# Expert layer: layernorm moved inside by chunks, W1 and W2 split separately, routing by the eight largest

## The chip, the cores and the metric

One core of one Trainium2 chip. The metric is the time of one execution on the device, in microseconds (us). Engines are named as in the profile: PE is TensorE, DVE VectorE, ACT ScalarE, POOL GpSimd, SP the SyncE queue that issues every DMA of this kernel.

## The reference, cut to what matters

Two layers over 2048 tokens (2 x 1024) of 128 features: decay attention between two ternary feed-forward layers, then softmax attention between two expert layers. Only the expert layer is changed. It runs twice, with the same weights, and is in short:

```
n = (x - mean(x)) / sqrt(var(x) + 1e-5)
prob = softmax(n @ gW + gb)                 # 15 routed experts, 3 are kept
gate[e] = prob[e] if e is among the top 3, else 0
for e in 0..16:                             # the shared expert is cut in two halves (e = 0, 1; gate 1)
    h = gelu(n @ W1[e] + b1[e])             # 128 -> 256
    out += gate[e] * (h @ W2[e] + b2[e])    # 256 -> 128
x = x + 0.5 * n + 0.5 * out
```

## The kernel before

`program` runs six steps one after the other, each in a block of its own that all engines enter together. Expert layers are steps 3 and 5. In front of each stands `layernorm_phase` (L43 to L90), a block by itself: statistics of 16 token tiles on DVE, a square root on ACT, 16 normalizations, 16 transposes on PE, four copies to `xT` on ACT.

`expert_ffn_phase` (L1344) then works on four chunks of 512 tokens. An expert is eight units: chunk u // 2, half u % 2 of the 256 hidden features. For 32-bit accuracy every operand is held as a rounded part and a rest (`_hi`, `_lo`, both fp32r), and a product is three matmuls. Each engine has an order written out by hand, in unit numbers counted from 0 to 135:

- PE, slot u: `go_up(u)` (three matmuls, L1502 to L1504, into one of four `up` banks, after `gelu_done` of unit u - 4), then `go_down` of unit u - 6 (L1510 to L1512, into `acc`, after `lo_done` of that unit).
- ACT, slot u: gelu of unit u (L1578), then `h_hi` of unit u - 2 (L1565).
- DVE, slot u: `gated` of unit u - 1 (L1607, from expert 2 on, a product with that expert's row of gates), then `h_lo` of unit u - 3 (L1612). Both read two operands in SBUF.
- POOL: `split(e)` makes `w_hi` (L1474) and `w_lo` (L1476) of an expert from `raw`, 512 columns at once, W1 and W2 together. It waits until all downs of expert e - 2 are done, since its buffer is one of two.
- SP: `next_w` and `next_g` load the next raw weights and the next row of gates, in one program order.

Unit 0 of an expert waits for both halves of its split (`w_step`). Routing: PE forms all logits before the first up (L1483); DVE subtracts the maximum, ACT takes the exponential, DVE divides, makes 28 comparisons of each expert with the later and the earlier ones (L1630, `beats`, POOL clears it first), sums them to a rank (L1636) and sets `gates` (L1638). Before unit 12 (`TURN_AT`) PE turns the gates, ACT copies them to `gatesT`, and SP writes them to DRAM and loads each row back for all partitions. The gates' bias product (`add_bias`, L1526) stands at unit 20. `add_normed` (L1644) adds 0.5 n to x on DVE. `ternary_ffn_phase` has its own layernorm by chunks: `x_stats`, `combine`, `invert` on POOL (L251, L253: add and power) and `norm`.

## Time and profile before

| what | us |
|---|---|
| median of 3 runs | 1498.95 (1489.07 to 1499.38) |
| profiled execution, its own time | 1492.46 |
| its span, first to last instruction | 1490.7 |
| step 3 with its layernorm, 331.2 to 571.3 in the trace | 240 |
| step 5 with its layernorm, 1243.8 to 1484.9 | 241 |

The 1.8 us between own time and span lie outside the instructions. All positions below are us from the span's start.

### The profile page before, as it was taken

To read this page: it belongs to the slowest core of one execution; us is meant where nothing else is said; L and a number is where in the kernel's file an instruction comes from. 1 tells how busy PE (TensorE), PEld (TensorE's weight loads), DVE (VectorE), ACT (ScalarE), POOL (GpSimd) and SP (SyncE) were. 2 spreads that over 40 slices of the span, in tenths; PEclk is the share of its full clock that TensorE was granted. 3 is DMA by queue.
4 is the path that set the end of the run, shared out by engine and by line. 5 is a ranking of instruction groups with operands and counts; after the bars stand their busy time and mean duration, and the time that the engine had idled before them with its cause. 6 is when DMAs were issued, how large, how long until landed. Compare 5 with 4: busy or idle time off the path is not lost. (4 is left out here: it accounts for less than half of the span.)

```text
span 1490.7 us, 28720 instructions
## 1 busy us (share of the span) xinstructions
PE 1270.0 (85%) x9634; PEld 953.1 (64%) x9634; DVE 1053.3 (71%) x2098; ACT 816.3 (55%) x1679; POOL 401.8 (27%) x349
## 2 busy tenths in 40 slices
PE   3775589687999995799999999999999986899997
PEld 3632455475777773567777777777777765577776
DVE  4745668568799996566666666666666655799997
ACT  2434244255778883455455554555545553678886
POOL 1235434122222222422222232222232202022220
PEclk9988679797999996799999999999999996999999
DMA  4000000000233220000000000000000000123232
GB/s 139 1 0 0 0 2 2 1 1 22 110 106 106 106 99 8 4 3 5 5 2 6 0 7 0 7 0 7 0 7 0 1 4 15 75 97 114 106 106 64
DMA packets 18488, 49.89 MB, mean 33 GB/s; under 512 B 2514, under 2 KB 9042, under 8 KB 14418
## 3 DMA queue, kind: packets, MB, share of 16 engines
q1 hardware_dynamic: 18420, 49.01, 9.5%
q8 instruction: 40, 0.66, 0.2%
q14 instruction: 28, 0.23, 0.1%
HBM read 47.67 MB, written 1.33 MB: 33 GB/s over the span
## 5 line engine op out<-in xcount | busy, mean ns | idle before, releaser
L1228 ACT ACTIVATE layer_prob<-layer_score,layer_neg_max 128x1024 f32<-128x1024 f32 (+7 forms) x256 | 189.3, 742 | 272.9 <-DVE layer_neg_max L1290 158.9
L1578 ACT ACTIVATE layer_h<-layer_up,layer_raw 128x512 f32<-128x512 f32 x272 | 187.4, 690 | 86.1 <-PE layer_up L1504 70.2
L1205 DVE COPY layer_probT<-layer_turned 128x384 f32<-128x384 f32 (+1 forms) x192 | 93.3, 486 | 154.4 <-PE layer_turned L1137 153.3
L1607 DVE TENSOR_TENSOR layer_gated<-layer_h,layer_gate 128x512 f32<-128x512 f32 x240 | 191.6, 798 | 13.5 <-DMA layer_gate<-layer_gate_rows 9.2
L1137 PE MATMUL layer_turned<-ident,layer_prob 128*128 128x128 f32 x1152 | 177.1, 281 | 24.1 <-ACT layer_probT L1210 24.1
L1063 POOL TENSOR_TENSOR layer_by_sin<-layer_by_sin,rope 128x512 f32<-128x512 f32 x64 | 82.5, 1289 | 412.3 <-DVE layer_by_sin L1274 412.2
L1612 DVE TENSOR_TENSOR layer_h_lo<-layer_gated,layer_h_hi 128x512 fp32r<-128x512 f32 x240 | 190.9, 797 | 0.0
L1137 PEld LDWEIGHTS layer_turned<-ident,layer_prob 128*128 128x128 f32 x1152 | 125.6, 141 | 65.9 <-ACT layer_probT L1210 28.4
L1155 PE MATMUL layer_out<-layer_probT,layer_v 128*64 128x128 f32 x2304 | 154.0, 278 | 12.1 <-ACT layer_probT L1210 7.7
L1118 PE MATMUL layer_score<-layer_k,layer_q 64*128 64x512 f32 (+3 forms) x768 | 161.8, 526 | 2.2 <-ACT layer_prob L1228 2.2
L1565 ACT ACTIVATE layer_h_hi<-layer_gated 128x512 fp32r<-128x512 f32 x240 | 148.9, 622 | 0.0
L1290 DVE TENSOR_REDUCE layer_neg_max<-layer_score 128x1 f32<-128x1024 f32 (+3 forms) x128 | 124.6, 1014 | 31.0 <-PE layer_score L1123 31.0
L1155 PEld LDWEIGHTS layer_out<-layer_probT,layer_v 128*64 128x64 f32 x2304 | 123.7, 136 | 24.1 <-ACT layer_probT L1210 7.5
L1474 POOL TENSOR_TENSOR layer_w_hi<-layer_raw,layer_zeros 128x512 fp32r<-128x512 f32 x34 | 55.8, 1642 | 301.6 <-PE layer_acc L1512 301.6
L1502 PE MATMUL layer_up<-layer_n_hi,layer_w_hi 128*128 128x512 f32 x272 | 111.4, 410 | 26.7 <-POOL layer_w_lo L1476 26.2
L1510 PE MATMUL layer_acc<-layer_h_hi,layer_w_hi 128*128 128x512 f32 x272 | 108.3, 398 | 2.3 <-DVE layer_h_lo L1612 1.4
L1210 ACT ACTIVATE layer_probT<-layer_turned 128x512 f32<-128x512 f32 (+1 forms) x192 | 105.2, 548 | 8.5 <-PE layer_turned L1137 8.2
L1503 PE MATMUL layer_up<-layer_n_lo,layer_w_hi 128*128 128x512 f32 x272 | 107.4, 395 | 0.0
L1504 PE MATMUL layer_up<-layer_n_hi,layer_w_lo 128*128 128x512 f32 x272 | 107.3, 395 | 0.0
L1512 PE MATMUL layer_acc<-layer_h_hi,layer_w_lo 128*128 128x512 f32 x272 | 106.0, 390 | 0.0
L1511 PE MATMUL layer_acc<-layer_h_lo,layer_w_hi 128*128 128x512 f32 x272 | 105.9, 390 | 0.0
L1118 PEld LDWEIGHTS layer_score<-layer_k,layer_q 64*128 64x128 f32 x768 | 64.4, 188 | 57.5 <-issue 55.0
(227 smaller groups left out, 2346.7 us busy)
## 6 DMA issues: line engine op xcount, KB each, us to landing
layer_gate<-layer_gate_rows SPq DMA_DIRECT2D x30, 1024.0 KB, 4.6
layer_raw<-in_experts SPq DMA_DIRECT2D x34, 257.0 KB, 2.7
rope<-in_rope SPq DMA_DIRECT2D x1, 2048.0 KB, 8.1
layer_w_in<-in_attn_in SPq DMA_DIRECT2D x8, 128.0 KB, 2.0
out<-x SPq DMA_DIRECT2D x1, 1024.0 KB, 5.1
layer_w_in<-in_attn_in SPq DMA_DIRECT2D x8, 64.0 KB, 1.7
layer_w_out<-in_attn_out SPq DMA_DIRECT2D x8, 64.0 KB, 1.7
maa_w<-in_maa_w SPq DMA_DIRECT2D x1, 320.0 KB, 7.8
```

What stands on the lines that cost most here:

```text
L1118: pe.matmul(score[:, base + at:base + upto], q[OWN[head], b, P * i:P * i + P], k[OWN[head], b, at:upto], start=True, stop=(upto < cols), s ...
L1137: mm = pe.transpose(turned[:, z % 2, P * (kb - lo):P * (kb - lo) + P], prob[:, n % NPROB, head, P * kb:P * kb + P], s.ident[:, :])
L1155: pe.matmul(out[OWN[head], 0, :], v[:, TB * b + kb, OWN[head]], probT[:, n % NTURNED, head, P * kb:P * kb + P], start=(kb == 0), stop=(kb ...
L1228: act.activation(prob[:, n % NPROB, head, 0:P * (i + 1)], score[:, at:at + P * (i + 1)], ACT.Exp, bias=neg_max[:, n, head:head + 1], accum ...
L1290: dve.tensor_reduce(neg_max[:, n, head:head + 1], score[:, at:at + cols], AX_X, ALU.max, negate=True)\
L1502: pe.matmul(slot, w_hi[:, parity, cols], n_hi[:, k, :], start=True, stop=False)
L1503: pe.matmul(slot, w_hi[:, parity, cols], n_lo[:, k, :], start=False, stop=False)
L1510: pe.matmul(acc[:, k, :], w_hi[:, parity, cols], h_hi[:, u, :], start=first, stop=False, skip_group_check=True)
L1565: act.activation(h_hi[:, u, :], (h if shared(e) else gated)[:, u % RING, :], ACT.Copy).then_inc(hi_done, 1)
L1578: act.activation(h[:, u % RING, :], up[:, u % RING, :], ACT.Gelu, bias=raw[:, parity, u % 2:u % 2 + 1])\
L1607: dve.tensor_tensor(gated[:, u % RING, :], h[:, u % RING, :], gate[:, parity, 512 * (u // 2):512 * (u // 2) + 512], ALU.mult).then_inc(gat ...
L1612: dve.tensor_tensor(h_lo[:, u, :], (h if shared(e) else gated)[:, u % RING, :], h_hi[:, u, :].bitcast(F32), ALU.subtract).then_inc(lo_done, 1)
```

## The change

- `layernorm_phase` no longer stands in front of steps 3 and 5. DVE takes statistics and normalizes chunk by chunk inside the expert block; POOL makes 1/std by a power, and does `split` of expert 0 between chunk 0 and chunk 1. PE turns chunks 0 and 1 before the first up, chunk 2 behind up 1, chunk 3 behind up 3, into banks of `acc`. ACT rounds (`round_input`) and keeps (`keep_input`) each chunk between its gelus.
- Logits are formed per chunk (`route`) behind ups 3, 5, 6 and 7, each after `keep_input` of its chunk.
- Routing: 16 `max` (eight largest of 15, one per token tile), a memset that overwrites places 4 to 8 with -1, 16 `match_replace` that zero the three largest in a copy, and one subtraction for `gates`. The 28 comparisons, the rank and POOL's clearing of `beats` and `gatesT` go.
- `split` is four operations of 256 columns: W1 hi and lo as soon as all ups of expert e - 2 are done (`w1_step`), W2 hi and lo when its downs are done (`w2_step`). `go_up` waits for W1, `go_down` of unit 0 for W2.
- The raw weights of experts 0 and 1 are loaded in `load_phase` (two more DMAs on SP), and for step 5 at the end of step 3, into a `raw` that stays allocated.
- `next_g` waits for the gated products instead of `lo_done`; `add_bias` moves to unit 16 and uses 17 rows.
- The downs are fp32r in three products, before and after.

```diff
-NORMED_APART = (1, 3, 4, 5)
+NORMED_APART = (1, 4)
 def load_phase(nc, s, d):
+            for e in range(2):
+                sp.dma_start(s.raw[:, e, :], d["experts"][e, :, :]).then_inc(s.raw_loaded[e], 16)
             sp.wait_ge(loaded, 16 * 5)
 # POOL
+                for step, half, freed in ((w1_step, slice(0, F), up_done), (w2_step, slice(F, 2 * F), down_done)):
+                    if not known(e) or e >= 2:
+                        pool.wait_ge(freed, at - UNITS)
+                    pool.tensor_tensor(w_hi[:, parity, half], w[:, half], zeros[:, :], ALU.add).then_inc(step, 1)
+                    pool.wait_ge(step, e * 2 + 1)
+                    pool.tensor_tensor(w_lo[:, parity, half], w[:, half], w_hi[:, parity, half].bitcast(F32), ALU.subtract)\
+                        .then_inc(step, 1)
+            for c in range(NC):
+                invert(c)
+                if c == 0:
+                    split(0, 0, 0)
-            pool.memset(beats[:, :, :, :], 0.0).then_inc(zeroed, 1)
-            pool.memset(gatesT[:, :], 0.0).then_inc(zeroed, 1)
-                pool.wait_ge(down_done, at - UNITS)
-                pool.tensor_tensor(w_hi[:, parity, :], w, zeros[:, :], ALU.add).then_inc(w_step, 1)
 # PE
+                    if known(at) and at + u == 0:
+                        turn_input(0)
+                        turn_input(1)
                     go_up(e, at, u, parity)
-                    if known(at) and at + u == TURN_AT + 2 * RING:
+                    for stage, c in {1: ((turn_input, 2),), 3: ((route, 0), (turn_input, 3)), 5: ((route, 1),),
+                                     6: ((route, 2),), 7: ((route, 3),)}.get(at + u if known(at) else -1, ()):
+                        stage(c)
+                    if known(at) and at + u == TURN_AT + RING:
                         add_bias()
 # ACT
+                    for stage, c in {0: ((round_input, 1),), 1: ((keep_input, 0),), 2: ((round_input, 2),),
+                                     3: ((keep_input, 1),), 4: ((round_input, 3), (keep_input, 2)),
+                                     5: ((keep_input, 3),)}.get(at + u if known(at) else -1, ()):
+                        stage(c)
+                    if known(at) and at + u == 6:
+                        act.wait_ge(gate_step, 3)
+                        act.activation(prob[:, :, :], score[:, :, :], ACT.Exp).then_inc(exp_done, 1)
 # DVE, routing
+                    dve.max(top8[:, t, :], prob[:, t, :]).then_inc(compared, 1)
+                    dve.match_replace(rest[:, t, :], top8[:, t, :], prob[:, t, :], 0.0).then_inc(chosen, 1)
+                dve.memset(top8[:, :, TOP:8], -1.0).then_inc(compared, 1)
+                dve.tensor_tensor(gates[:, S:E, :].rearrange("p e t -> p t e"), prob[:, :, :], rest[:, :, :], ALU.subtract)\
+                        step = at + u - LO_LAG
+                        if step == 2:
+                            best_score()
+                        if step == 3:
                             softmax()
+                            best(range(NT))
+                        if step == 4:
+                            leave_three()
+                            choose(range(NT // 2))
+                        if step == 5:
+                            choose(range(NT // 2, NT))
+                            set_gates()
+                        if 6 <= step < 6 + NC:
+                            add_normed(step - 6)
 # DVE, before its loop
+            x_stats(0)
+            combine(0)
+            x_stats(1)
+            combine(1)
+            norm(0)
+            norm(1)
+            low_input(0)
+            x_stats(2)
+            combine(2)
+            low_input(1)
+            x_stats(3)
+            combine(3)
+            norm(2)
+            norm(3)
+            low_input(2)
+            low_input(3)
```

## Rows read from the trace of the kernel before

**Rows 1.** Windows of step 3: us, busy us of each engine, granted clock, DMA

```profile
core 0: us, PE busy (x) PEld busy (x) DVE busy (x) ACT busy (x) POOL busy (x), PEclk, DMA share, GB/s
331.19:341.70 10.51, 4.19 (x16) 2.84 (x16) 8.89 (x50) 4.05 (x7) 0.00 (x0) 0.68 0.00 1
341.70:349.50 7.80, 5.20 (x32) 5.12 (x32) 3.15 (x5) 4.42 (x7) 7.66 (x7) 0.63 0.22 69
392.54:548.85 156.31, 145.41 (x626) 116.40 (x625) 154.56 (x210) 125.72 (x209) 42.43 (x27) 1.00 0.32 109
```

**Rows 2.** Timeline, two experts of step 3: start, us, engine, line, operation, [idle <-releaser]

```profile
464.59 1.84 POOL L1474 TENSOR_TENSOR layer_w_hi<-layer_raw,layer_zeros 128x512 fp32r<-128x512 f32 x1 [8.66 <-PE layer_acc L1512]
465.20 1.78 DVE L1612 TENSOR_TENSOR layer_h_lo<-layer_gated,layer_h_hi 128x512 fp32r<-128x512 f32 x1
...
466.90 1.76 DVE L1607 TENSOR_TENSOR layer_gated<-layer_h,layer_gate 128x512 f32<-128x512 f32 x1
468.25 0.49 PE L1502 MATMUL layer_up<-layer_n_hi,layer_w_hi 128*128 128x512 f32 x1 [1.02 <-POOL layer_w_lo L1476]
468.58 0.68 DVE L1612 TENSOR_TENSOR layer_h_lo<-layer_gated,layer_h_hi 128x512 fp32r<-128x512 f32 x1
469.19 0.68 DVE L1607 TENSOR_TENSOR layer_gated<-layer_h,layer_gate 128x512 f32<-128x512 f32 x1
469.74 0.39 PE L1502 MATMUL layer_up<-layer_n_hi,layer_w_hi 128*128 128x512 f32 x1
471.10 0.39 PE L1502 MATMUL layer_up<-layer_n_hi,layer_w_hi 128*128 128x512 f32 x1
477.39 1.58 DVE L1612 TENSOR_TENSOR layer_h_lo<-layer_gated,layer_h_hi 128x512 fp32r<-128x512 f32 x1
```

**Rows 3.** POOL's splits by width: ns min/median/max of one, first and last start

```profile
L1474 POOL TENSOR_TENSOR layer_w_hi<-layer_raw,layer_zeros x34: 1090/1643/1837, 347.1 to 1462.5; 128x512 fp32r<-128x512 f32 x34
L1055 POOL TENSOR_TENSOR layer_w_hi<-layer_w_in,layer_zeros x8: 723/732/734, 584.3 to 1099.6; 128x256 fp32r<-128x256 f32 x8
```

**Rows 4.** Timeline: layernorm by chunks in the first ternary layer

```profile
23.64 0.36 DVE L338 BATCH_NORM_AGGREGATE layer_moments<-layer_stats 128x2 f32<-128x6 f32 x4
25.57 1.11 DVE L343 TENSOR_SCALAR normed<-x,layer_moments,layer_rstd 128x128 f32<-128x128 f32 x4 [0.54 <-POOL layer_rstd L253]
```

**Rows 5.** Timeline: start of both expert steps with their layernorm

```profile
331.19 3.19 DVE L60 BATCH_NORM_STATS2 norm_stats<-x 128x6 f32<-128x128 f32 x16 [1.25 <-PEq L1796]
334.30 1.15 DVE L63 BATCH_NORM_AGGREGATE norm_moments<-norm_stats 128x2 f32<-128x6 f32 x16
346.98 0.41 DVE L1671 TENSOR_TENSOR layer_score<-layer_up,gate_b 128x240 f32<-128x240 f32 x1 [3.90 <-PE layer_up L1483]
349.51 0.79 PE L1502 MATMUL layer_up<-layer_n_hi,layer_w_hi 128*128 128x512 f32 x1 [2.57 <-POOL layer_w_lo L1476]
...
1243.82 3.19 DVE L60 BATCH_NORM_STATS2 norm_stats<-x 128x6 f32<-128x128 f32 x16 [0.32 <-PEq L920]
```

**Rows 6.** Timeline: routing, the turn of the gates, the first gated product

```profile
354.45 1.89 DVE L1630 TENSOR_TENSOR layer_beats<-layer_prob 128x224 f32<-128x224 f32 x9
367.16 3.90 DVE L1636 TENSOR_REDUCE layer_rank<-layer_beats 128x240 f32<-128x3600 f32 x1
371.09 0.56 DVE L1638 SCALAR_TENSOR_TENSOR layer_gates<-layer_rank,layer_prob 128x240 f32<-128x240 f32 x1
374.69 0.48 PE L1502 MATMUL layer_up<-layer_n_hi,layer_w_hi 128*128 128x512 f32 x1
386.51 0.69 DVE L1607 TENSOR_TENSOR layer_gated<-layer_h,layer_gate 128x512 f32<-128x512 f32 x1 [4.81 <-DMA layer_gate<-layer_gate_rows]
1288.18 0.77 PE L1502 MATMUL layer_up<-layer_n_hi,layer_w_hi 128*128 128x512 f32 x1
```

**Rows 7.** Timeline: the last load issued, and DVE's first work behind it

```profile
12.47 0.44 SPq L113 DMA_DIRECT2D rest_holds_f<-in_rest_holds  x1
13.41 0.69 DVE L165 TENSOR_REDUCE tern_part<-w_fc 128x1 f32<-128x512 f32 x1 [10.40 <-PEq L93]
```

More of the change, by code:

```diff
@@ L1353, in expert_ffn_phase @@
     TURN_AT = 12
+    ROUNDED = UNITS
     UNROLLED = 3
-    COMPARISONS = [(e, later) for e in range(R) for later in (False, True) if (e < R - 1 if later else e > 0)]
     PAIRS = (E - UNROLLED - 2) // 2
@@ L1406, in all_experts, with x_turn, tiles @@
                 expert(e, e * UNITS, e % 2)
+        def x_turn(c):
+            return acc[:, c % (NC - 1), :]
+        def tiles(c):
+            return range(TPC * c, TPC * c + TPC)
         def shared(e):
@@ new lines, in invert, with expert @@
+            def invert(c):
+                at = slice(TPC * c, TPC * c + TPC)
+                pool.wait_ge(moments_done, TPC * (c + 1))
+                pool.tensor_scalar(var_eps[:, at], moments[:, at, 1], LN_EPS, None, ALU.add).then_inc(var_done, 1)
+                pool.wait_ge(var_done, c + 1)
+                pool.tensor_tensor(rstd[:, at], var_eps[:, at], power[:, :], ALU.pow).then_inc(rstd_done, 1)
+            def expert(e, at, parity):
+                if not (known(e) and e == 0):
+                    split(e, at, parity)
@@ L1480, in _ @@
+            pool.memset(power[:, :], -0.5).then_inc(zeroed, 1)
+            pool.memset(zeros[:, :], 0.0).then_inc(zeroed, 1)
+            pool.wait_ge(zeroed, 2)
+            for c in range(NC):
+                invert(c)
+                if c == 0:
+                    split(0, 0, 0)
+            pool.memset(gates[:, 0:S, :], 1.0).then_inc(zeroed, 1)
+            all_experts(pool, expert)
         @block.tensor
         def _(pe):
-            for t in range(NT):
-                mm = pe.matmul(logits[:, t, :], token_tile(s.xT, t), s.gate_w[:, :], start=True, stop=True)
@@ L1484, in _, with turn_input, route @@
-            mm.then_inc(logits_done, 1)
+            def turn_input(c):
+                if c == NC - 1:
+                    pe.wait_ge(n_split, 1)
+                    pe.wait_ge(xT_done, 1)
+                for t in tiles(c):
+                    pe.wait_ge(normed_done, t + 1)
+                    turn = pe.transpose(x_turn(c)[:, P * (t % TPC):P * (t % TPC) + P], s.normed[:, t, :], s.ident[:, :])
+                turn.then_inc(x_turned, 1)
+            def route(c):
+                pe.wait_ge(xT_done, c + 1)
+                for t in tiles(c):
+                    mm = pe.matmul(logits[:, t, :], token_tile(s.xT, t), s.gate_w[:, :], start=True, stop=True)
+                mm.then_inc(logits_done, 1)
```

163 lines of the change are left out of this document (87 added, 76 removed).

## The prediction

> **What bounds the kernel now.** I read the windows of step 3 first, then the timeline of one split of weights, then the step's start. From 392.54 to 548.85 lie 13 experts, so one takes 156.31 / 13 = 12.02 us; PE is busy 93% and DVE 99% at full granted clock [rows 1]. PE's own need is 8 units of 471.10 - 469.74 = 1.36 us, 10.88 us [rows 2]. The missing 1.1 us is one wait per expert, 1.02 us at unit 0 for `w_lo` [rows 2]. But DVE is close behind: two products per unit, 469.19 - 468.58 = 0.6 us apart (the 0.68 us of a record overlap by 0.08; I take 0.602), make 16 x 0.602 = 9.63 us per expert. To this come the stops while POOL splits: the two products that meet POOL's two operations take 1.78 and 1.76 us in one expert and 1.58 us each in the next, where 0.68 is usual [rows 2]. That is 2.18 and 1.80 us, 1.99 us per expert in the mean, so DVE needs 11.62 us and has only 0.40 us of slack. Who takes away PE's wait meets DVE next.
>
> POOL and DVE exclude each other here: the product that starts 0.6 us behind POOL's 1.84 us operation ends 0.55 us after it [rows 2]. The Trainium skill (SBUF — State Buffer, § Who interferes with whom) says the same as a rule: a DVE instruction with two SBUF inputs and a GpSimd instruction that reads SBUF block each other for the whole instruction. By that rule halving the width and doubling the count wins nothing on DVE, the row's finding; it speaks against expecting PE's 10.88 us.
>
> The start is a chain: in step 3 the layernorm runs 331.19 to 341.70 with PE at a clock of 0.68, then 7.80 us pass in which POOL clears and splits and PE forms logits, and the first up is at 349.51 [rows 1, 5]. Gates are ready at 371.09 + 0.56 = 371.65 and unit 12 starts at 374.69, which is 43.5 us after 331.19 [rows 5, 6]; in step 5 it is 1288.18 - 1243.82 = 44.4 us. The first gated product starts 386.51 - 374.69 = 11.8 us later, held by the gates' way through DRAM [rows 6]; that way is unchanged. From it on DVE is the chain to the end of the step.
>
> **The steady experts.** W1's split now needs only the ups of expert e - 2, and W2's is needed six units later, so both are ready several units early and PE's 1.02 us wait goes. What is late next is DVE: 9.63 us plus four stops. No row has a 256-column operation that DVE meets. The 512-wide operation takes 1.09 us alone [rows 3] and stops DVE for 0.90 us in its shorter form (1.58 - 0.68), 1.10 in its longer [rows 2]: 0.19 less than its own time, if the longer one is 1.29 alone. A 256-wide operation takes 0.73 us alone [rows 3]: a stop of 0.54. If it gained by the address as the 1.09 us form does (half of 0.19), it would be 0.63 and 0.44. So four stops cost 1.76 to 2.16 us; I take the middle, 1.96, as before the two forms alternated. An expert takes 9.63 + 1.96 = 11.59 us, 0.43 less than 12.02, and 0.23 to 0.63 between the ends. Experts 3 to 16 are 14 per step, 28 in all: 28 x 0.43 = 12.0 us saved (6.4 to 17.6). PE can run about two slots ahead of DVE (ring of four, downs six behind, rests three behind), 2.7 us, more than one pair of stops, so DVE isn't starved between them. I take 0.4 us per expert, 11.2 in all, for what is lost where it is. The earlier `next_g` only moves a load that nobody waits for in these stretches. The 17-row bias product costs PE the same; at unit 16 instead of 20 it falls into the 11.8 us in which DVE waits for the gates anyway.
>
> **The start, step by step** (T is us after the block's first DVE instruction). Statistics of four tiles take 4 x 3.19 / 16 = 0.8 us, their combining 0.36 [rows 4, 5]. From combining's end, 24.00, to `norm` at 25.57 1.6 us pass, POOL's add and power [rows 4]; so norm(0) runs at T 2.7 to 3.8. Now POOL does four operations of 0.63 to 0.73 us with 0.08 between, 2.9 to 3.2 us, before it inverts chunk 1: norm(1) starts at about 7.2 and ends at 8.3. `low_input(0)` stands behind norm(1) on DVE's queue, so nothing of chunk 0 is ready before 8.9, and the first up is at T 9, against 349.51 - 331.19 = 18.3: 9.3 us earlier. This gain isn't kept. Chunk 2's transposes stand behind up 1 and wait for norm(2) (statistics 3 and another 1.6 us on POOL lie before it): T 12.9. Then PE runs up 2, 3, the first quarter of the logits, chunk 3's turn, and so on to `route(3)` behind up 7. That is 5.20 us of logits [rows 1], 6 ups and 1 down of 0.68, two turns of 0.5 to 1, and a wait for chunk 3's rounding, keeping and the first rests, since `go_down(0)` needs all four chunks out of `acc`: logits complete at T 24.5 to 28, I take 25.5. Before it was 346.98 - 331.19 = 15.8. So the router begins 10 us later, and must be shorter by more than that.
>
> It is. Before, 346.98 to 371.65 is 24.7 us, with 28 comparisons, the rank of 3.90 us and rests, downs and the clearing between them. Nine comparisons of 1120 elements per partition take 1.89 us, which fits 1 element per ns and 0.07 us each; the 16 small combinings take 1.15 / 16 = 0.07 us each too [rows 5, 6]. `max` on 15 elements is then about 0.09 us, 16 of them 1.4; `match_replace`, if it is two instructions, 0.16 and 2.6. No row shows either; up to 0.15 and 0.25 us (the 0.15 of a single small combining's record is my upper end for one) they cost 2.4 and 4.0. After the logits: bias, maximum and subtraction 1.5; exponential 0.5; sum, reciprocal, product 1.1; maxima 1.4; a rest 0.6; memset 0.2; replacing 2.6; a rest 0.6; subtraction 0.5: 9.0, with hand-overs 9.5 us. Gates at T 35 (33.5 to 39). The page VectorE: DVE Perf Modes of the Trainium skill (§ Rules for kernel authors) advises to minimize the number of operations, which speaks against 32 narrow ones; here their elements weigh more than their number by the rows.
>
> `turn_gates` waits for gelu 11, which needs the rest of unit 7, two rests and an `add_normed` behind `set_gates`: unit 12 starts at gates + 3.4 (before + 3.0). That is T 38.4 (36.9 to 42.4), against 43.5: 5.1 us saved in step 3. In step 5 PE stays at the low clock longer (the first matmul of unit 12 takes 0.77 us there, 0.48 in step 3 [rows 6]); I take T 39.0 against 44.4: 5.4. Together 10.5 us (3 to 14).
>
> **The loads.** DVE's first work comes 0.5 us behind SP's last issue, and an issue takes 0.44 us and 0.04 between [rows 7]: two more delay all engines by 0.96 us. The loads themselves nobody waits for. At step 3's end SP issues the next two beside the last downs: nothing.
>
> **Sum.** 1492.46 - 11.2 - 10.5 + 1.0 = 1471.8 us on the profiled execution's own time. The runs shown spread from 1489.07 to 1499.38 with a median of 1498.95, 6.5 above the profiled one; the change is taken off either, and I put my number at 1474, a little above the profile's sum.
>
> **The rivals.**
> 1. POOL's halves hardly stop DVE, and PE becomes the bound at 10.88 us: 28 x 1.14 = 31.9 instead of 11.2, giving 1451. For it: an operation that meets a DVE idle moment costs nothing. Against it: DVE has no such moments when 99% busy. 10%.
> 2. The start gives nothing back: logits at T 28 and slow `max` and `match_replace`, unit 12 at T 43.5 as before. The experts alone give 1492.5 - 10.2 = 1482. For it: the chunk chain is in order on three engines, and the clock of 0.68 [rows 1] doubles PE's steps. 20%.
> 3. Slower: each 256-wide operation stops DVE as long as a 512-wide one did, 0.9 to 1.1 us, because a product once blocked loses its turn. An expert takes 9.63 + 4.0 = 13.6 us: 28 x 1.6 = 45 us more, less 9.5: 1528. It decides where a stop costs over 0.68 us: then an expert takes 12.36 us and 28 x 0.34 eats the start's 9.5. Against it: 512-wide stops are shorter than the operation itself. 5%.
> 4. The change doesn't do what it says: PE still waits at unit 0, because SP's order (`next_g` before `next_w`) or POOL's order holds W1 back, and the start wins little: 1485 to 1494. Against it: W1's load needs only the gelus of expert e - 2 and has some eight units of room. 10%.
>
> **How the numbers follow.** Forecast 55%: 1465 to 1481. To hold 8 in 10 the range takes in rival 2 and part of 4, and below stops short of rival 1: 1457 to 1489. About 1% (15 us) is what a measurement of this kernel can tell from no change. The forecast saves 20.7 us, 1.4%; faster by more than 1% is nearly all of the forecast and rival 1, 0.66; within 1%, 0.28; slower 0.06.
>
> **What would show it.** Right: no wait of up unit 0 on POOL; an expert of 11.4 to 11.8 us with DVE at 99% and two pairs of stopped products of about 1.2 us; PE's small waits now on `gated` or `h_lo`; first up at T 9, logits at 25.5, gates at 35, unit 12 at 38.4. Wrong: an expert at 12 or above with stops over 0.7 us, or an expert near 10.9; gates at T 39 or later, from small operations of over 0.2 us or from a PE that waits for `keep_input` and `low_input`.

## The result and the profile after

| | median us | lowest to highest | runs |
|---|---|---|---|
| before | 1498.02 | 1487.42 to 1503.65 | 17 |
| changed | 1484.21 | 1478.43 to 1493.83 | 17 |

The ratio is 0.9925 (95% interval 0.9901 to 0.9949): faster by 0.75%, some 11 us, and not by the 24 forecast. (The medians are 13.8 us apart, but nearly all runs of before fall into two groups, one near 1488 and one above 1495, so its median says less than the ratio.) The range of 1457 to 1489 holds the time; the forecast of 1474 missed it by 10 us. The profiled execution of the changed kernel took 1490.53 us with a span of 1488.7, that of before 1492.46 with 1490.7. So this trace shows 2 us of gain only; it is 6 us above the changed kernel's median.

First the two expert stages by landmarks, each a difference to the start of the stage's first VectorE row (331.19 and 1243.82 before, 333.15 and 1242.57 after; T in us, step 3 / step 5). Rows of the later experiments stand in the same table, since everything is read from it.

| kernel | first up | unit 12 | first gated | expert 3 | expert 16 | end |
|---|---|---|---|---|---|---|
| before | 18.3 / 18.4 | 43.5 / 44.4 | 55.3 / 56.2 | 65.0 / 66.3 | 220.8 / 221.9 | 240.1 / 241.1 |
| changed | 8.5 / 8.5 | 35.3 / 35.3 | 48.2 / 48.8 | 55.7 / 57.2 | 214.4 / 216.0 | 238.2 / 240.4 |
| 1 hand-over | 8.5 / 8.5 | 35.3 / 35.3 | 47.7 / 48.5 | 57.2 / 57.3 | 208.7 / 208.7 | 230.8 / 229.2 |
| 2 one split | 8.1 / 8.1 | 34.6 / 34.6 | 47.1 / 47.6 | 59.7 / 58.1 | 215.5 / 213.8 | 234.7 / 233.1 |
| 3 halves alone | 17.2 / 17.5 | 43.3 / 45.0 | 55.4 / 57.4 | 63.2 / 65.1 | 226.4 / 227.5 | 245.5 / 246.6 |
| 4 rounding on ACT | 7.1 / 7.1 | 35.3 / 33.0 | 48.1 / 46.6 | 57.2 / 55.9 | 198.6 / 197.4 | 217.8 / 216.6 |
| 6 halves together | 8.5 / 8.5 | 34.9 / 34.9 | 47.7 / 49.2 | 58.9 / 60.4 | 228.9 / 231.4 | 248.1 / 250.6 |
| 7 router alone | 15.8 / 15.7 | 37.0 / 37.1 | 49.6 / 49.6 | 62.0 / 62.0 | 220.0 / 219.9 | 239.3 / 239.2 |
| 8 old router | 8.1 / 8.1 | 47.6 / 44.1 | 60.6 / 56.8 | 72.1 / 68.2 | 228.0 / 223.9 | 247.3 / 243.2 |
| 11 short breaks | 8.5 / 8.5 | 35.7 / 35.7 | 48.7 / 48.9 | 60.8 / 59.2 | 223.8 / 222.4 | 244.7 / 243.3 |

The start did more than forecast: unit 12 is 8.2 and 9.1 us earlier, expert 3 9.4 and 9.1. Then it is given back: the 13 experts from 3 to 16 take 158.7 and 158.8 us against 155.8 and 155.6, and the tail from expert 16's first up to the end 23.9 and 24.5 against 19.3 each. Together 18.5 - 6.2 - 9.8 = 2.5 us gained in the two stages. The start in the timeline of the changed kernel, which answers to [rows 5, 6]:

```profile
333.15 0.87 DVE L1746 BATCH_NORM_STATS2 layer_stats<-x 128x6 f32<-128x128 f32 x4 [1.25 <-PEq L1909]
...
341.66 0.77 PE L1549 MATMUL layer_up<-layer_n_hi,layer_w_hi 128*128 128x512 f32 x1 [0.21 <-DVE layer_n_lo L1761]
...
355.81 0.41 DVE L1765 TENSOR_TENSOR layer_score<-layer_acc,gate_b 128x240 f32<-128x240 f32 x1 [2.63 <-PE layer_acc L1532]
...
363.93 0.57 DVE L1712 TENSOR_TENSOR layer_gates<-layer_prob,layer_rest 128x240 f32<-128x240 f32 x1
...
368.46 0.50 PE L1549 MATMUL layer_up<-layer_n_hi,layer_w_hi 128*128 128x512 f32 x1 [0.36 <-ACT layer_gatesT L1619]
...
381.38 0.69 DVE L1679 TENSOR_TENSOR layer_gated<-layer_h,layer_gate 128x512 f32<-128x512 f32 x1 [5.88 <-DMA layer_gate<-layer_gate_rows]
```

Where it goes back stands in GpSimd's group (from the answer on that line; ns min/median/max), which answers to [rows 3]:

```profile
L1491 POOL TENSOR_TENSOR layer_w_hi<-raw,layer_zeros x68: 634/754/14807, 335.8 to 1456.1; 128x256 fp32r<-128x256 f32 x68
```

The median is the expected 0.75 us, but the longest rounding takes 14.8. Ten of the 68 last 3.2 to 14.8 us. One of them in the timeline, to be held against [rows 2]:

```profile
467.07 0.68 DVE L1679 TENSOR_TENSOR layer_gated<-layer_h,layer_gate 128x512 f32<-128x512 f32 x1
467.31 9.97 POOL L1491 TENSOR_TENSOR layer_w_hi<-raw,layer_zeros 128x256 fp32r<-128x256 f32 x1 [3.72 <-DMA raw<-in_experts]
467.67 0.68 DVE L1684 TENSOR_TENSOR layer_h_lo<-layer_gated,layer_h_hi 128x512 fp32r<-128x512 f32 x1
...
476.11 0.68 DVE L1684 TENSOR_TENSOR layer_h_lo<-layer_gated,layer_h_hi 128x512 fp32r<-128x512 f32 x1
477.36 0.64 POOL L1493 TENSOR_TENSOR layer_w_lo<-raw,layer_w_hi 128x256 fp32r<-128x256 f32 x1
...
478.13 0.49 PE L1549 MATMUL layer_up<-layer_n_hi,layer_w_hi 128*128 128x512 f32 x1 [2.99 <-POOL layer_w_lo L1493]
```

GpSimd's operation begins at 467.31 and can't run: VectorE starts a product every 0.60 us without a break, 15 of them from 467.67 to 476.11, none lengthened. When its work is used up at 476.8, the operation is over within half a microsecond, at 477.28. By then TensorE is at up 0 of the next expert and lacks `w_lo`. The last expert is hit worst, since W2's half is late for its downs:

```profile
545.07 14.32 POOL L1491 TENSOR_TENSOR layer_w_hi<-raw,layer_zeros 128x256 fp32r<-128x256 f32 x1 [3.58 <-PE layer_acc L1566]
559.47 0.64 POOL L1493 TENSOR_TENSOR layer_w_lo<-raw,layer_w_hi 128x256 fp32r<-128x256 f32 x1
...
560.16 0.50 PE L1564 MATMUL layer_acc<-layer_h_hi,layer_w_hi 128*128 128x512 f32 x1 [3.62 <-POOL layer_w_lo L1493]
```

Half of the experts from 4 on take 10.88 to 11.02 us, TensorE's own time; the five longest of those from 3 on, each with such a rounding in it, 14.0 to 15.5.

### The profile page after: what moved, and what is told of

The parts are those of the page before. It is cut to its first block and busy times, and to the rows that moved or that the text cites. A ratio compares the mean times of both kernels' runs of the same rounds, so it can differ in the third digit from the quotient of the medians.

```text
span 1488.7 us, 29188 instructions
## 1 busy us (share of the span) xinstructions
PE 1271.3 (85%) x9634; PEld 956.2 (64%) x9634; DVE 1021.5 (69%) x2134; ACT 813.6 (55%) x1674; POOL 504.6 (34%) x431
## 5 line engine op out<-in xcount | busy, mean ns | idle before, releaser
L1653 ACT ACTIVATE layer_h<-layer_up,raw 128x512 f32<-128x512 f32 x272 | 186.9, 687 | 91.3 <-PE layer_up L1551 79.7
L1491 POOL TENSOR_TENSOR layer_w_hi<-raw,layer_zeros 128x256 fp32r<-128x256 f32 x68 | 148.5, 2184 | 221.9 <-DMA raw<-in_experts 121.5
L1679 DVE TENSOR_TENSOR layer_gated<-layer_h,layer_gate 128x512 f32<-128x512 f32 x240 | 181.5, 756 | 49.6 <-ACT layer_h L1653 36.4
L1684 DVE TENSOR_TENSOR layer_h_lo<-layer_gated,layer_h_hi 128x512 fp32r<-128x512 f32 x240 | 182.8, 763 | 0.0
L1564 PE MATMUL layer_acc<-layer_h_hi,layer_w_hi 128*128 128x512 f32 x272 | 111.6, 410 | 9.0 <-POOL layer_w_lo L1493 7.7
L1565 PE MATMUL layer_acc<-layer_h_lo,layer_w_hi 128*128 128x512 f32 x272 | 109.2, 401 | 0.0
```

The source lines that it names most:

```text
L1491: pool.tensor_tensor(w_hi[:, parity, half], w[:, half], zeros[:, :], ALU.add).then_inc(step, 1)
L1564: pe.matmul(acc[:, k, :], w_hi[:, parity, cols], h_hi[:, u, :], start=first, stop=False, skip_group_check=True)
L1653: act.activation(h[:, u % RING, :], up[:, u % RING, :], ACT.Gelu, bias=raw[:, parity, u % 2:u % 2 + 1])\
L1679: dve.tensor_tensor(gated[:, u % RING, :], h[:, u % RING, :], gate[:, parity, 512 * (u // 2):512 * (u // 2) + 512], ALU.mult)\
L1684: dve.tensor_tensor(h_lo[:, u, :], (h if shared(e) else gated)[:, u % RING, :], h_hi[:, u, :].bitcast(F32), ALU.subtract).then_inc(lo_done, 1)
```

## The experiments

Theory A, read from the rows above: a busy VectorE can keep GpSimd out for as long as it doesn't pause. I call that a lock-out. The rivals: the roundings are long for another reason (the load, the width), or the separate halves did pay and the loss is elsewhere.

**Experiments 1 to 4.** 1 makes VectorE stop once for each half; in its `expert`, behind `low_hidden`:

```
+                    if (u in (4, 7)) and not (known(e) and e == E - 1):
+                        dve.wait_ge(w1_step if u == 4 else w2_step, e * 2 + 3)
```

> The changed kernel, and in addition VectorE stops once per weight half: at units 4 and 7 of each expert it waits until GpSimd has rounded the next expert's W1 (then W2) half. What is computed is unchanged. Theory A (lock-out): in the changed kernel a narrow rounding that asks for its turn while VectorE runs its products back to back every 0.60 us is sometimes kept out until VectorE runs dry (8.5 to 14.8 us for an operation that takes 0.64 us), TensorE then waits 3.6 to 4 us, and the last expert's tail is 4.6 to 5.2 us longer. With the hand-over no rounding lasts over 1.5 us, TensorE's waits of 4 us for the split are gone, experts take 10.9 to 11.8 us instead of 12.2, the tails go back from 23.9 and 24.5 to about 19.3 us: 16 to 26 us less than the changed kernel, 1458 to 1470 us. Theory B (the roundings are long for another reason, the load of the weights or the width, and VectorE's pace has no part in it): roundings over 3 us stay, and the time stays at 1478 to 1494 us or rises by the two added stops.

2 puts the 512-wide split back (`split` as before, waiting for `down_done`, `zeros` 512 wide).

> The changed kernel with only the weight split put back: one rounding and one subtraction 512 wide per expert, both after the last down unit of the expert that used the buffer. What is computed is unchanged. Theory A (lock-out of the narrow splits): the start keeps its gain (unit 12 some 35.3 us after the stage's first instruction, against 43.5 and 44.4), experts take 11.98 us as before, the tail is 19.3 us again, no rounding is longer than 2.2 us: 1498 less 17 for the starts, 1 less for units 12 to 24, plus 1 for the loads, 1481 us, spread smaller than that of the changed kernel. Theory C (the separate halves pay, as forecast, and the missing microseconds are elsewhere): the 11 us they were to save come back as a loss, 1490 to 1496 us.

3 is the kernel before with the changed kernel's `split` loop:

```
+                for step, half, freed in ((w1_step, slice(0, F), up_done), (w2_step, slice(F, 2 * F), down_done)):
```

> The kernel before with only W1 and W2 split at separate times, in four operations 256 wide. What is computed is unchanged. Forecast of the prediction for this part alone: 28 experts by 0.4 us, 11.2 us less than before, 1487 us. Theory A (lock-out): a few of the 68 roundings last 8 to 15 us, most experts take 10.9 us but the ones behind a long rounding 12.3 to 15.5, and a tail is longer when the last rounding of W2 is caught: mean 12.0 to 12.3 us per expert, 1494 to 1508 us, no gain or a small loss. The rival of the narrow operation that stops VectorE for 0.9 to 1.1 us each: 1540 us or more.

4 moves the roundings; GpSimd keeps `w_lo`, released by `w1_hi` and `w2_hi`:

```
+                    if u in ACT_AT and not (known(e) and e in (0, E - 1)):
+                        weight_hi(e + 1, second, 1 - parity)
...
+                act.activation(w_hi[:, parity, half], raw[:, parity, 2:ROW][:, half], ACT.Copy).then_inc(w2_hi if second else w1_hi, 2)
...
-                    pool.tensor_tensor(w_hi[:, parity, half], w[:, half], zeros[:, :], ALU.add).then_inc(step, 1)
```

> The changed kernel with the roundings of the expert weights moved from GpSimd to ScalarE (two 128x256 copies per expert, after its units 4 and 7; those of experts 0 and 1 at the stage's start); GpSimd keeps the two subtractions. What is computed is unchanged. Theory A (lock-out by VectorE of GpSimd alone, ScalarE isn't kept out): no rounding over 0.7 us; VectorE is stopped twice instead of four times, 9.63 + 2 x 0.5 = 10.6 us per expert, under TensorE's 10.88, and ScalarE has 9.8 + 0.9 = 10.7 us; experts take 10.9 to 11.2 us, tails 19.3 us or less: 28 x 1.1 + 10 = 41 us less than the changed kernel, about 1443 us (1435 to 1460). If a subtraction can be kept out as a rounding can, some of them last over 3 us, and the time is 1465 to 1485. Theory B': it isn't VectorE that keeps the splits out (the weights are late): the copies on ScalarE wait as long, gelu behind them too, 1485 us or more.

| | median us (runs) | range | ratio to before | experts 3 to 16, us each | longest w_hi |
|---|---|---|---|---|---|
| 1 | 1468.76 (6) | 1467.04 to 1472.86 | 0.983 [0.980, 0.986] | 11.65 | 5.58 |
| 2 | 1479.43 (6) | 1478.22 to 1479.85 | 0.989 [0.986, 0.992] | 11.98 | 1.85 |
| 3 | 1500.46 (12) | 1496.30 to 1509.60 | 1.005 [1.002, 1.007] | 12.52 | 14.88 |
| 4 | 1442.03 (6) | 1441.03 to 1446.94 | 0.965 [0.962, 0.968] | 10.88 | 0.42 |

Theory A has all four times: 1, 3 and 4 lie within its bounds, 2 is 2 us under its number. Rival B would have left 1 at 1478 or more, and C would have made 2 slower than the changed kernel. It isn't slower: its ratio is 0.989 where the changed kernel's is 0.9925, on another chip and with overlapping intervals, so it isn't shown that 2 is the faster of the two; its six runs lie within 1.6 us where the changed kernel's spread over 15. 3 shows that the halves alone gain nothing, where 1487 was forecast; its experts take 12.52 us, more than the 12.0 to 12.3 expected of it.

One expectation of 1 failed, and it tells more than the time: 15 roundings still last 5.1 to 5.6 us. They end where VectorE was made to stop:

```profile
463.90 5.25 POOL L1491 TENSOR_TENSOR layer_w_hi<-raw,layer_zeros 128x256 fp32r<-128x256 f32 x1 [3.62 <-PE layer_acc L1566]
...
469.23 0.64 POOL L1493 TENSOR_TENSOR layer_w_lo<-raw,layer_w_hi 128x256 fp32r<-128x256 f32 x1
469.34 1.07 DVE L1679 TENSOR_TENSOR layer_gated<-layer_h,layer_gate 128x512 f32<-128x512 f32 x1 [0.69 <-POOL layer_w_hi L1491]
```

In 4 the window of 13.3 experts shows TensorE busy without a gap at full clock and VectorE at 97% (columns as in [rows 1]):

```profile
392.00:537.00 145.00, 145.00 (x641) 120.10 (x640) 140.63 (x214) 134.16 (x240) 24.20 (x26) 1.00 0.30 109
```

ScalarE's copy is never longer than 0.42 us in its line's answer:

```profile
L1622 ACT ACTIVATE layer_w_hi<-raw x68: 399/408/417, 328.9 to 1417.4; 128x256 fp32r<-128x256 f32 x68
```

One subtraction of GpSimd's 68 was caught, for 3.73 us in expert 2 of step 5; it had asked in the ninth product of a run. 4 is the version that beats both kernels: 53 us under before on the same chip (1494.98). Not all of that is the lock-outs': it also takes two of the four stops from VectorE, as its expectation reckoned.

**Experiments 5 to 8.** Open was why a lock-out strikes only some requests, and what the parts of the start are worth.

5 is a kernel of its own. Per request, with `case` and width k from the list:

```
dve.wait_ge(served, n + 1)
op = dve.tensor_tensor(gated[:, u // 2, :], source[:, u % 4, :], gate[:, u % 4, :], ALU.mult)
...
act.activation(spent[:, 0:width], free(h[:, 0:2, :])[:, 0:width], ACT.Copy).then_inc(asked, 1)
...
pool.tensor_tensor(w_hi[:, 0:width], s.raw[:, 0, 2:2 + width], zeros[:, 0:width], ALU.add).then_inc(served, 1)
```

> A measurement by itself: the network is left out and the output is the input x. VectorE runs 48 bursts of 18 products 128x512 (multiply and subtract in turn, as in the experts), back to back; from its third product ScalarE is released, copies 16 + 64k columns (k = 0 to 11, so that its end moves by some 0.6 us through the product that is then running), and releases one GpSimd addition. Four cases of 12: products without waits; each with a wait that has long been met, as in the experts; the same with GpSimd's operation 512 wide instead of 256; the same with one operand of VectorE's product in PSUM. Theory A (VectorE back to back keeps GpSimd out whenever no product has to wait): in the first three cases some or all GpSimd operations last until their burst ends, about 8 us, whatever the width, and others 0.7 to 1.2 us; with an operand in PSUM the case may be free of it. If it is the point within the product at which GpSimd asks that decides, short and long sort by k. Rival (the width, or the weights' load landing at the same time, makes the long ones): with 512 wide, or with no load under way at all, as here, every one is 0.6 to 1.9 us.

6 changes one word of the changed kernel:

```
-                for step, half, freed in ((w1_step, slice(0, F), up_done), (w2_step, slice(F, 2 * F), down_done)):
+                for step, half, freed in ((w1_step, slice(0, F), down_done), (w2_step, slice(F, 2 * F), down_done)):
```

> The changed kernel with W1's half of the split released by the last down unit like W2's (the four narrow operations one behind the other, where the old two wide ones stood). What is computed is unchanged. If the time of the request decides (the old split always asked just as VectorE, which had run dry, took up its next product), W1's roundings are never over 1.3 us, TensorE's wait at unit 0 shrinks since the W1 pair is ready some 1.3 us sooner than the wide pair was, and a lock-out is seen, if at all, at W2's rounding, which asks in the middle of VectorE's run: 1455 to 1475 us. If narrow operations are kept out as such: roundings of 8 us and more of W1 too, 1480 us or more.

7 puts the new router into the kernel before:

```
+                            best(range(NT))
+                        if at + u == 1:
+                            leave_three()
+                            choose(range(NT // 2))
...
-                        if at + u < 10:
-                            compare(COMPARISONS[3 * (at + u):3 * (at + u) + 3])
```

> The kernel before with only the router by top eight (maxima and replacements in place of the 28 comparisons and the rank; layernorm, loads and split as before). What is computed is unchanged. It takes about 6 us of VectorE's work (28 comparisons 6.1 us and the rank 3.9, against some 4 us) from ahead of the gates in each of the two stages: if unit 12 hangs on the gates, both stages' unit 12 comes 5 to 6 us earlier, 1487 us (1485 to 1489). If it hangs on the layernorm and the inputs, 1495 to 1499 us, no gain.

8, the other way round, on the kernel of experiment 2:

```
-                            best(range(NT))
+                            compare(COMPARISONS[0:10])
```

> The kernel of experiment 2 (changed kernel, one split per expert as before) with the old comparisons and rank put back, ten comparisons each behind the low parts 3 and 4, eight and the rank behind 5. What is computed is unchanged. Against experiment 2 (1479 us): some 6 us more VectorE work ahead of the gates in each stage. If both parts of the start are worth something on their own, unit 12 comes 4 to 6 us later than in experiment 2 and the time is 1487 to 1491 us; if the layernorm inside gives it all, 1479 to 1482 us.

5 refuted its own theory in the main: of 48 requests 47 were served within 0.63 to 1.66 us, at the next product's start or the one behind it, also when 512 wide, and with an operand in PSUM every one in 0.63 or 0.64 us. One was kept out, the first:

```profile
24.54 7.80 POOL L1859 TENSOR_TENSOR w_hi<-raw,zeros 128x256 fp32r<-128x256 f32 x1 [9.83 <-ACT spent L1849]
```

I read it first as a matter of hitting the product's start to 0.01 us. What really set it apart was that ScalarE had to load a table first (1.28 us), and so asked 3.62 us into the burst, where all others asked 2.2 to 2.8 us into theirs.

6 took 1505.86 us (1504.42 to 1509.54, 6 runs; ratio 1.010 [1.006, 1.013]). The first of its expectations failed outright, and of the second only the time held: W1's roundings were kept out in every second expert, not for 8 us and more but for 4.71 to 4.81 us (5.2 at its first place), although they were released by the last down as the wide one had been. They asked 6.7 us behind VectorE's last stop:

```profile
487.34 4.79 POOL L1491 TENSOR_TENSOR layer_w_hi<-raw,layer_zeros 128x256 fp32r<-128x256 f32 x1 [6.57 <-PE layer_acc L1566]
```

7 took 1487.88 us (12 runs, 1480.70 to 1493.99) against 1488.81 for before on the same chip, ratio 0.997 [0.995, 1.000]. Its unit 12 came 6.5 and 7.3 us earlier, more than the 5 to 6 expected, but the 11 us that this was to save (1487 against 1498) became 0 to 0.5%; that the time itself stands at 1487 is owed to a chip on which before takes 1488.81. The table shows the gain of 5.7 and 6.6 us still there at the first gated product and 3.0 and 4.3 at expert 3, then 0.8 and 1.9 at expert 16. Sooner gates let VectorE run longer without a break in expert 2, and a split, this one 512 wide, is kept out:

```profile
381.20 5.64 POOL L1473 TENSOR_TENSOR layer_w_hi<-layer_raw,layer_zeros 128x512 fp32r<-128x512 f32 x1 [12.04 <-PE layer_acc L1511]
386.92 1.26 POOL L1475 TENSOR_TENSOR layer_w_lo<-layer_raw,layer_w_hi 128x512 fp32r<-128x512 f32 x1
388.32 0.79 PE L1501 MATMUL layer_up<-layer_n_hi,layer_w_hi 128*128 128x512 f32 x1 [4.48 <-POOL layer_w_lo L1475]
```

So the width isn't the cause. 8 took 1499.27 us (12 runs, 1497.02 to 1503.76; ratio 1.005 [1.003, 1.008]), 20 us over experiment 2 by the medians, which are of two chips, and 23 us by the two stages' ends in the table, where 8 to 12 were expected: unit 12 is 13.0 and 9.5 us later. The routing from the score's start to the start of the instruction that sets `gates` takes 13.7 instead of 8.1 us (28 comparisons and the rank 9.6 us of VectorE, the 16 maxima and 16 replacements 3.8). The score itself comes 7.4 and 3.9 us later, 2.5 of that by a flaw of the experiment: GpSimd clears `beats` while chunk 3's `norm` runs, which then takes 5.8 us instead of 3.2. The rest stands in TensorE's rows: it waits for that `norm` three times, 0.77 to 1.01 us each (0.17 in experiment 2), and behind these waits its granted clock falls from 1.00 to 0.50 (in step 3 from 347.5 to 361, in step 5 for some 3 us), so that a quarter of the logits takes 1.72 us instead of 0.96. The stretch before the score in step 3, in 8 and in 2 (columns as in [rows 1]):

```profile
350.00:358.00 8.00, 8.00 (x30) 7.13 (x30) 0.46 (x1) 2.60 (x4) 0.00 (x0) 0.50 0.01 2
350.00:355.20 5.20, 5.20 (x37) 4.74 (x36) 1.86 (x4) 4.08 (x6) 0.00 (x0) 1.00 0.02 3
```

As run, the inside layernorm with the old router (T 47.6 / 44.1) is no better at unit 12 than the kernel before (43.5 / 44.4). But if the clock's fall comes of these waits, which isn't tested, 7.4 and 3.9 us of that are the flaw's; without them I estimate 40.2 in both stages, 3 to 4 us better than before. With the 6.5 and 7.3 us of the router alone that is about the 8.2 and 9.1 of the changed kernel: each part brings something at unit 12, the router more. No run without the flaw shows it.

**Experiments 9 and 10.** What separates kept-out requests from the others?

9 has the four cases in one kernel (here the request by a load):

```
+                sp.dma_start(s.raw[:, 0, :], s.experts[0, :, :]).then_inc(s.raw_loaded[0], 16)
...
+                    pool.wait_ge(s.raw_loaded[0], 16 * (loads.index(n) + 2))
```

> A measurement by itself: the network is left out and the output is the input x. As experiment 5, bursts of 24 products with long-met waits, GpSimd's addition always 256 wide, in four cases. 60 requests released by ScalarE, 12 columns apart (some 0.01 us each, through the whole product of 0.60 us); 30 of 24 columns with ScalarE copying 128x512 and TensorE running matmuls through the burst; 24 released by the landing of a 257 KB load; 24 released by a matmul. In experiment 5 one of 36 was kept out, the one whose start fell on a product's start to 0.01 us. Theory A1 (the moment of the request within some 0.01 us decides): a few neighbouring k of the first case last until the burst's end (10 us and more), the rest 0.65 to 1.25 us, and the long ones of the other cases show the same place in the product. Theory A2 (what runs beside decides: ScalarE and TensorE busy as in the experts, or the releaser): long ones in the busy case or behind the load or the matmul in a third of the trials, none or nearly none in the first case. Rival: none is kept out anywhere, and what keeps them out in the kernel isn't in this measurement.

Served: all 60 released by ScalarE through the whole product (0.64 to 1.21 us), all 30 beside busy ScalarE and TensorE, the first 16 released by a matmul. Kept out: all 24 released by a load, and the last 8 released by a matmul. Two neighbours of the matmul case, 0.02 us apart in their burst:

```profile
1969.28 0.66 POOL L1890 TENSOR_TENSOR w_hi<-raw,zeros 128x256 fp32r<-128x256 f32 x1 [14.42 <-PE bank L1876]
1984.38 11.47 POOL L1890 TENSOR_TENSOR w_hi<-raw,zeros 128x256 fp32r<-128x256 f32 x1 [14.45 <-PE bank L1876]
```

The burst of the first began at 1965.73, of the second at 1980.81: requests 3.55 and 3.57 us into an unbroken run. Sorted that way, experiments 5 and 9 part cleanly: 141 requests up to 3.55 us served (those beside PSUM operands left out; the 146 and 3.46 in the next expectation were a first count), 33 from 3.57 us on kept out until the burst's end. Neither A1 nor A2 was right; place in the product, releaser and neighbours aren't needed to tell them apart (the loads all asked late, but ScalarE's and the matmuls' requests lie on both sides). 3.57 us is six products of 0.60. Experiment 10 asks whether time or number counts.

```
CASES = (("512", 512, 24, range(1, 17)), ("256", 256, 44, range(1, 31, 2)), ("1024", 1024, 12, range(0, 8)),
         ("psum", 512, 24, range(1, 17, 2)), ("psum every 4th", 512, 24, range(1, 17)), ("one input", 512, 24, range(1, 17, 2)))
...
                    if u == x:
                        op.then_inc(begun, 1)
```

> A measurement by itself: the network is left out and the output is the input x. All requests are released by ScalarE (16 columns), the product that starts it is moved from the 2nd to the 17th of the burst. In experiments 5 and 9 what told the kept-out requests from the others was how long VectorE had been running without a gap when they came: all 146 up to 3.46 us were admitted at the next product's start, all 33 from 3.57 us on waited for the burst's end. Theory T (time since VectorE's last gap decides, some 3.5 us): with products 512 wide the requests behind the 2nd to the 4th product are served in 0.6 to 1.2 us and those behind the 6th and later wait for the burst's end (24 x 0.60 us = 14.4 us from its start); with products 256 wide (some 0.33 us) the change comes at about the 10th product, with 1024 wide (some 1.14 us) at about the 3rd. Theory N (the number of products decides, six): it comes at the 6th product at every width. An operand in PSUM in every product: none kept out. One in every fourth product: if such a product lets GpSimd in and starts the count anew, none lasts over 2.5 us. One input (tensor and two scalars): not known, either none kept out (0.64 us as with PSUM) or as with two. Rival of both (the releaser decides: only loads and matmuls, ScalarE never): no request is kept out in any case.

A request comes some 0.4 us behind the end of the product that starts it. GpSimd's rows for products 512 wide (request started by the 4th, then by the 5th product), 256 wide (2nd, 4th), 1024 wide (4th, 5th), with a PSUM operand in each (16th) and in every fourth, and with one input (2nd, 4th):

```profile
49.99 0.71 POOL L1853 TENSOR_TENSOR w_hi<-raw,zeros 128x256 fp32r<-128x256 f32 x1 [14.97 <-ACT spent L1844]
65.67 11.54 POOL L1853 TENSOR_TENSOR w_hi<-raw,zeros 128x256 fp32r<-128x256 f32 x1 [14.97 <-ACT spent L1844]
260.50 0.77 POOL L1853 TENSOR_TENSOR w_hi<-raw,zeros 128x256 fp32r<-128x256 f32 x1 [1.28 <-ACT spent L1844]
276.56 13.52 POOL L1853 TENSOR_TENSOR w_hi<-raw,zeros 128x256 fp32r<-128x256 f32 x1 [15.28 <-ACT spent L1844]
539.19 1.24 POOL L1853 TENSOR_TENSOR w_hi<-raw,zeros 128x256 fp32r<-128x256 f32 x1 [14.15 <-ACT spent L1844]
554.57 8.05 POOL L1853 TENSOR_TENSOR w_hi<-raw,zeros 128x256 fp32r<-128x256 f32 x1 [14.14 <-ACT spent L1844]
717.57 0.64 POOL L1853 TENSOR_TENSOR w_hi<-raw,zeros 128x256 fp32r<-128x256 f32 x1 [15.09 <-ACT spent L1844]
816.63 1.91 POOL L1853 TENSOR_TENSOR w_hi<-raw,zeros 128x256 fp32r<-128x256 f32 x1 [14.95 <-ACT spent L1844]
959.34 0.77 POOL L1853 TENSOR_TENSOR w_hi<-raw,zeros 128x256 fp32r<-128x256 f32 x1 [3.76 <-ACT spent L1844]
968.69 6.81 POOL L1853 TENSOR_TENSOR w_hi<-raw,zeros 128x256 fp32r<-128x256 f32 x1 [8.57 <-ACT spent L1844]
```

With 256 wide a request 1.8 us into the run is kept out already (276.56), with 1024 wide one at 5.0 us is still served (539.19). So time doesn't decide; the number does, in this measurement between 3.4 and 5.4 products at 256 wide, 4.4 and 5.4 at 1024, and 4.8 and 5.8 at 512: at every width a request that came in the sixth product was kept out, and none that came in the fifth or before. Theory N holds, with five to six in place of six. The limit isn't the same everywhere: at 65.67 a request 3.49 us into the run is kept out, where experiment 9 served all up to 3.55 us. The products of 9 took turns between two forms, those of 10 didn't; whether that moves the limit I can't tell. A PSUM operand in every product keeps nobody out, and one in every fourth gives GpSimd its turn there (at most 1.91 us). But it doesn't start the count anew: the request at 816.63 came in the product right behind the second such one, was passed over by the next two and ran beside the third. The one-input form runs a 512-wide operation every 0.34 us here and keeps GpSimd out like the others.

The requests for `w_hi` in the traces of the kernels (before, changed, 1 to 3, 6 to 8 and 11) give nearly the same picture. Counted behind VectorE's last pause or the last product that GpSimd stopped: of some 260 that came while at most the fifth product of a run was under way none was kept out, of 44 in the sixth 24, of 30 in the seventh or later 28. What decides in the sixth I can't tell. The two of the last group that were admitted don't fit the rule; one is in the trace of before, where VectorE had made ten products without a break since 386.51:

```profile
392.54 1.84 POOL L1474 TENSOR_TENSOR layer_w_hi<-layer_raw,layer_zeros 128x512 fp32r<-128x512 f32 x1 [12.09 <-PE layer_acc L1512]
```

The other (experiment 3, at 1304.86) came in the eighth. Nor does the count hold beside the old router's short comparisons, which aren't in these numbers: at 360.98 of experiment 3 no gap stands between the last 37 instructions of VectorE, and the rounding was over in 1.37 us.

**Experiment 11** gives VectorE breaks, behind `low_hidden`:

```
+                        if u % 2 == 1:
+                            dve.wait_ge(lo_done, of * ROUNDED + (v + 1))
```

> The changed kernel, and VectorE waits behind every fourth product for its own last one to be written (a break of 0.17 us, as between the bursts of experiment 9, where the next product then came 0.77 us behind the last instead of 0.60). What is computed is unchanged. By experiments 5, 9 and 10 a GpSimd request is kept out only behind five to six products without a break, so none should be now, whoever releases it and whenever: no rounding over 1.3 us, the tails of both stages 19 to 20 us again, TensorE without waits of 4 us. VectorE pays four breaks: 9.63 + 1.96 + 4 x 0.17 = 12.3 us per expert at most, less where it would have waited anyway: experts 11.7 to 12.3 us, and 1470 to 1486 us. If the count starts anew only where VectorE is idle for longer, roundings of 8 to 15 us remain and the time is 1484 to 1500 us.

It took 1496.21 us (12 runs, 1494.44 to 1500.95; ratio 1.002 [1.000, 1.004]), over the 1470 to 1486 expected. The mechanism is as forecast, the price isn't:

```profile
L1491 POOL TENSOR_TENSOR layer_w_hi<-raw,layer_zeros x68: 635/740/1218, 331.1 to 1464.0; 128x256 fp32r<-128x256 f32 x68
```

No rounding is kept out, in either stage. But an expert takes 12.55 us in the mean, over the 12.3 I had as the upper end. Most breaks cost 0.29 us, not 0.17 (a product starts at 470.84, the one before it at 469.95, where 0.60 is usual), some more (0.72 at 467.23). With 0.29 the sum is 9.63 + 1.96 + 4 x 0.29 = 12.75 us, and nearly all experts from 5 on take 12.7 to 12.8. The tails are 20.9 us. Four breaks per expert cost more than the lock-outs did.

## Why the prediction was wrong

**What bounds the kernel: right.** TensorE's wait at unit 0 was the bound and VectorE close behind. Experiment 4, which lightens VectorE by two stops, runs at exactly the 10.88 us worked out for TensorE.

**The steady experts: the step that failed.** The forecast said 11.59 us, 11.2 us saved in all, and "DVE isn't starved". The changed kernel's experts 3 to 16 took 12.2 us and its tails 4.6 and 5.2 us more, 16 us lost by this trace. The stops were sized rightly: the two products of a stopped pair take 1.05 us and 1.15 us in the two forms instead of 0.60, stops of 0.45 and 0.55 where 0.44 and 0.54 were worked out; and where each half gets its turn late but surely (experiment 1) an expert takes 11.65 us. The starting value was a little high: 12.02 us was read between two splits, the first of which came early, and from first up to first up an expert of before takes 11.98, so 0.39 us was to be had and not 0.43; that is within what the forecast took off. What was missing is that VectorE and GpSimd don't simply take turns. I took from [rows 2] that a GpSimd operation is admitted at the next product. It was, because before, the split came right when TensorE's wait had let VectorE run dry: 27 of the 28 roundings of experts 3 to 16 in the trace of before start within 0.07 us of the first product of a new run. (The 28th, at 392.54, is the exception shown above.) The change removed that wait, and with it the break that had let the split in. The halves ask at their own times, in the middle of runs of 10 and more products.

**The rivals.** Rival 1 (TensorE's 10.88 us) is what the undisturbed experts did, and what experiment 4 made of all. Rival 3 came nearest to the mechanism, "a product once blocked loses its turn", with the roles reversed: GpSimd loses its turn, and VectorE not a nanosecond. A rival "GpSimd isn't let in" stood nowhere. The rule of the Trainium skill that I cited (SBUF — State Buffer, § Who interferes with whom) says who blocks whom, and that the one that issues first has the port for its whole instruction. The traces agree for a single meeting; that the next instruction of the same engine gets it again, up to 23 times in a row (from 1456.08 on in the changed kernel), has to be measured.

**The start: mechanism right, sizes off.** First up at T 8.5 (forecast 9), logits 22.7 (25.5), gates 31.4 (35), unit 12 at 35.3 in both stages (38.4 and 39.0). It saved 17.2 us at unit 12 instead of 10.5. One term was too small: from the gates' end to unit 12 it takes 4.0 us, not 3.4. The over-sized terms are the routing, 8.7 us from the score's start to the gates' end instead of 9.5 (16 maxima 1.31 us, forecast 1.4; a value load and a replacement together 0.14, forecast 0.16), and the logits in four parts, which cost 2.8 us less than taken. Experiment 7 adds that the router alone brings 6.5 and 7.3 us at unit 12; of the layernorm's share there is only the estimate of 3 to 4 us from experiment 8.

**The loads: right.** VectorE's first work moved from 13.41 to 14.51, 1.10 us for 0.96.

**The sum.** Without TensorE's and VectorE's losses by lock-outs, with experiment 1's experts (28 x 0.33 = 9 us saved) and the start as measured, the sum is 1492.5 - 18.5 - 9 + 1.1 = 1466 us; experiment 1 took 1469. Two errors of opposite sign met in the 1474, the start's 18.5 us by expert 3 in place of 10.5 and the experts' 16 us lost in place of 11.2 saved, and the larger stood in no rival. That the range holds 1484 is luck: it was drawn to take in a start that gives nothing back, and the start gave more than forecast.

## What to carry to other kernels

Before taking away a wait, ask what else it opens: a gap that looks like waste can be the one through which GpSimd gets at its operands, and the median of a group (0.75 us) won't show it where its maximum (14.8 us) does. Small work that a saturated VectorE can keep out belongs on an engine that it can't (here ScalarE's rounding, 42 us or 2.8% under the changed kernel, in part because VectorE is also stopped less), or, where it can be timed so, within the first products of a run; no kernel here was built that way.

## What the runs showed of the hardware

- A GpSimd operation with SBUF inputs that asks late in a run of VectorE products without a break isn't admitted until VectorE pauses; one that asks early is admitted at the next product's start or the one behind it. In experiments 5 and 9 (128x512) 141 of 141 requests up to 3.55 us were served and 33 of 33 from 3.57 us on kept out; in experiment 10 the limit lies between the fifth and the sixth product, and one at 3.49 us was kept out. In the kernels 28 of 30 were kept out from the seventh product on, for up to 14.9 us.
- In experiment 10 the number of VectorE's instructions decides, not the time: 1.8 us are too late at 256 wide, 5.0 us aren't at 1024. GpSimd's own width isn't the cause either: a 512-wide rounding was kept out for 5.64 us in experiment 7. The rule has its exceptions (392.54 of before, 1304.86 and 360.98 of experiment 3).
- A pause of 0.17 us starts the count anew (between the bursts of experiment 9). A product with a PSUM operand lets a waiting GpSimd operation in but doesn't start the count anew (experiment 10, one in every fourth: at most 1.91 us). Where every product had a PSUM operand GpSimd was never delayed (0.63 or 0.64 us, 20 of 20).
- A one-input operation on SBUF in float32 (0.34 us for 512 columns) keeps GpSimd out like a product does.
- ScalarE's copy of 128x256 took 0.41 us beside the same VectorE and was never longer than 0.42.
- TensorE's granted clock fell from 1.00 to 0.50 behind three waits of 0.77 to 1.01 us in experiment 8, and stood at 0.50 from 347.5 to 361; with a wait of 0.17 us at that place (experiment 2) it stayed at 1.00.
